# Pairs of x tiles read in 4 KB runs, with the tokens of a sequence stored even ones first

## The diff under test

A pair of x tiles (256 tokens) is read so that partition p takes rows 2p and 2p+1, two rows that are adjacent in memory. One tile of the pair then holds the even tokens, the other the odd ones, and a sequence lies as 16 columns in each of the two. The copies to rank order gather both halves, so that a sequence's tokens stand even ones first in `xx` and in everything behind it; the rows of the scattered output and the last stores put them back in order. Besides, the first window's products read `xx` at a constant address. The plan has one step more, which makes the token's number within its sequence for each partition.

```diff
+HALF_SEQ = T // 2
...
-PLAN_DIAG, PLAN_PLACE, PLAN_ALL = 11, 16, 19
+PLAN_DIAG, PLAN_PLACE, PLAN_ALL = 11, 16, 20
...
+        def sequence(row):
+            of = x_all.rearrange("p c (h m) -> p c h m", m=HALF_SEQ)
+            return of[:, :, bass.ds(row // T + row // (2 * P) * (P // HALF_SEQ), 2, P // HALF_SEQ), :]
+
+        def place_of(r):
+            return xx[:, :, (r + GAP) * T:(r + GAP) * T + T].rearrange("p c (h m) -> p c h m", m=HALF_SEQ)
...
-                eng.dma_start(out[bass.ds(at[s], T), :], o_tok[T * (j + s):T * (j + s) + T, t % NO, :]).then_inc(o_last, 16)
+                to = out[bass.ds(at[s], T), :].rearrange("(m e) d -> e m d", e=2)
+                eng.dma_start(to, o_tok[T * (j + s):T * (j + s) + T, t % NO, :]).then_inc(o_last, 16)
...
-                sp.dma_start(x_piece(k), x[P * i:P * i + P * n, :].rearrange("(t p) d -> p t d", p=P)).then_inc(x_in[k], 16)
+                two = x[2 * P * (i // 2):2 * P * (i // 2) + 2 * P, :].rearrange("(p e) d -> p e d", e=2)
+                sp.dma_start(x_piece(k), two[:, i % 2:i % 2 + n, :]).then_inc(x_in[k], 16)
...
-                at = (r + GAP) * T
-                pool.tensor_copy(xx[:, :, at:at + T], x_all[:, :, bass.ds(row[r], T)]).then_inc(ranks_by_pool, 1)
+                pool.tensor_copy(place_of(r), sequence(row[r])).then_inc(ranks_by_pool, 1)
...
-                at = (r + GAP) * T
-                act.activation(xx[:, :, at:at + T], x_all[:, :, bass.ds(row, T)], ACT.Copy).then_inc(ranks_by_act, 1)
+                act.activation(place_of(r), sequence(row), ACT.Copy).then_inc(ranks_by_act, 1)
...
+                moving = xx[:, c, GAP * T:GAP * T + n] if v == 0 else xx[:, c, bass.ds(at, n)]
                 return pe.matmul(banks(ob // 2)[:, ob % 2, 0:n], w_raw[:, item(v) % NW, c, P * ob:P * ob + P],
-                                 xx[:, c, bass.ds(at, n)], start=(c == 0), stop=(c == C - 1))
+                                 moving, start=(c == 0), stop=(c == C - 1))
...
+            dve.wait_ge(s_cols, 16)
+            step(dve.tensor_scalar(token[:, :], cst[:, P16:P16 + 1], 2.0, cst[:, ODD:ODD + 1], ALU.mult, ALU.add))
             dve.wait_ge(rows_ps_ready, 1)
-            dve.wait_ge(s_cols, 16)
-            dve.tensor_scalar(rows[:, :], rows_ps, cst[:, P32:P32 + 1], None, ALU.add).then_inc(rows_ready, 1)
+            settle()
+            dve.tensor_scalar(rows[:, :], rows_ps, token[:, :], None, ALU.add).then_inc(rows_ready, 1)
...
-                at = (r + GAP) * T
-                dve.tensor_copy(xx[:, :, at:at + T], x_all[:, :, bass.ds(row, T)]).then_inc(ranks_by_dve, 1)
+                dve.tensor_copy(place_of(r), sequence(row)).then_inc(ranks_by_dve, 1)
```

More of the change, by code:

```diff
@@ L101, in two_adapter_layers @@
         rows = sb("rows", [P, TILES], i32)
+        token = sb("token", [P, 1])
         odd_part = sb("odd_part", [P, TILES])
```

## The computation

```python
x = x + einsum('bsi,boi->bso', x, weight[adapter_ids])
base = einsum('bti,oi->bto', x, W) + b
h = einsum('bti,bir->btr', x, lora_As[adapter_mapping])
x = x + base + einsum('btr,bro->bto', h, lora_Bs[adapter_mapping]) * 2.0
```

## Baseline

| what | before |
|---|---|
| time, median of 3 (lowest to highest) | 153.38 us (153.2 to 153.47) |
| profiled execution, its own time | 153.56 us |
| profiled execution, span of the trace | 151.7 us |
| PE busy | 145.2 us (96%) |
| DVE / ACT / POOL busy | 52% / 30% / 38% |
| share of the chain that ended last: PE | 84% |
| share of that chain: DMA w_raw<-x | 6.0% |

### One profiled run, no edit

The page is one execution under the profiler, slowest core; times in us unless marked ns, Lnnn a source line. Parts: engine busy times, 40 slices in busy tenths (PEclk is TensorE's granted clock), DMA queues, the critical chain, the costliest instruction groups (busy, mean ns, idle before and its releaser), DMA issues.

```text
span 151.7 us, 2884 instructions
## 1 busy us (share of the span) xinstructions
PE 145.2 (96%) x938; PEld 131.3 (87%) x938; DVE 78.2 (52%) x175; ACT 44.8 (30%) x106; POOL 57.3 (38%) x102
## 2 busy tenths in 40 slices
PE   6999799999999999999999999999999999999990
PEld 5698689999898999999899998999898989898660
DVE  2655604549185366443842663556255525656831
ACT  3176801741055115220532153013202220314300
POOL 3000104302862393048504841487249026930400
PEclk9999999999999999999999999999999999999997
DMA  3999999969993767183918572758025011500322
GB/s 74 373 395 386 409 401 414 410 216 363 425 401 122 272 179 305 17 327 108 367 36 311 181 295 75 298 158 331 0 114 162 0 52 64 167 2 0 140 71 69
DMA packets 9055, 32.21 MB, mean 212 GB/s; under 512 B 1296, under 2 KB 1616, under 8 KB 6992
## 3 DMA queue, kind: packets, MB, share of 16 engines
q1 hardware_dynamic: 6160, 23.82, 42.2%
q0 software_dynamic: 2400, 7.87, 14.7%
q10 hardware_dynamic: 480, 0.33, 0.7%
HBM read 27.82 MB, written 4.19 MB: 211 GB/s over the span
## 4 chain that ended last, share of the span: by engine, by line
PE 84%; DMA 6%; DVE 3%; SPq 3%; issue 1%; ACT 0%; ACTq 0%
PE PA L486 45%; PE PB L525 8%; PE PB L526 8%; PE PB L527 8%; DMA w_raw<-x 6%; PE PB L536 4%; SPq L224 2%; PE PB L545 2%; PE PB L544 2%; PE PB L476 1%; DVE o_tok L730 1%; PE PA L436 1%; PE PA L525 1%; PE PA L527 1%; PE PA L526 1%
## 5 line engine op out<-in xcount | busy, mean ns | idle before, releaser
L486 PE MATMUL PA<-xx,w_raw 128*128 x512 | 71.2, 297 | 0.8 <-ACT xx L354 0.8
L486 PEld LDWEIGHTS PA<-xx,w_raw 128*128 128x128 f32 x512 | 69.2, 191 | 2.9 <-issue 1.2
L309 POOL DMA_INDIRECT out<-o_tok,rows x14 | 16.1, 1148 | 48.9 <-DVE o_tok L730 48.6
L690 DVE TENSOR_TENSOR xx<-PA,xx 128x256 f32 (+4 forms) x32 | 15.4, 481 | 30.7 <-PE PA L486 30.5
L304 POOL CAST a_parts<-a_slots 128x128 fp32r x64 | 21.8, 386 | 8.7 <-issue 8.7
L525 PE MATMUL PB<-w_hi,own 128*128 128x512 f32 x56 | 22.0, 393 | 0.0
L526 PE MATMUL PB<-w_lo,own 128*128 128x512 f32 x56 | 21.9, 391 | 0.0
L527 PE MATMUL PB<-w_hi,own 128*128 128x512 f32 x56 | 21.8, 389 | 0.0
L294 POOL DMA_INDIRECT b_raw<-lora_b,lora_rows x16 | 16.4, 1026 | 4.6 <-issue 4.6
L730 DVE TENSOR_TENSOR o_tok<-PB,bias_sb 128x512 f32<-128x512 f32 x14 | 9.6, 686 | 14.8 <-PE PB L545 14.7
L376 ACT ACTIVATE h_low<-PB 64x256 f32<-64x256 f32 x8 | 3.0, 381 | 46.7 <-PE PB L536 46.7
(11 more groups left out here) (98 smaller groups left out, 118.3 us busy)
## 6 DMA issues: line engine op xcount, KB each, us to landing
w_raw<-weights SPq DMA_DIRECT2D x15, 1024.0 KB, 6.1
w_raw<-x SPq DMA_DIRECT2D x7, 512.0 KB, 7.0
w_raw<-weights SPq DMA_DIRECT2D x4, 256.0 KB, 5.6
w_raw<-w SPq DMA_DIRECT2D x1, 1024.0 KB, 10.6
w_raw<-lora_a SPq DMA_DIRECT2D x1, 1024.0 KB, 12.8
w_raw<-x SPq DMA_DIRECT2D x2, 256.0 KB, 9.1
bias_sb<-bias SPq DMA_DIRECT2D x1, 256.0 KB, 13.5
b_raw<-lora_b,lora_rows POOLq DMA_INDIRECT x16, 5.5
```

Source lines behind the costliest of these rows:

```text
L309: pool.indirect_dma_start(out, bass.IndirectOffsetOnAxis(ap=rows[:, t:t + 1], axis=0), o_tok[:, t % NO, :], None).then_inc(o_out[t % NO], 16)
L486: return pe.matmul(banks(ob // 2)[:, ob % 2, 0:n], w_raw[:, item(v) % NW, c, P * ob:P * ob + P], xx[:, c, bass.ds(at, n)], start=(c == 0), ...
L690: dve.tensor_tensor(xx[:, obs, bass.ds(to, n)], banks(h)[:, :, 0:n], xx[:, obs, bass.ds(at, n)], ALU.add)\
```

## On the chip

Change in run time: +5.5%.

The changed kernel takes 162.01 us (median of six, 161.55 to 162.22) against 153.47 us for the kernel before (median of six, 153.20 to 153.68): 1.0551 times as long, with a 95% interval of 1.0532 to 1.0570. The span of the profiled execution grew from 151.7 to 160.0 us.

What follows compares the result with a forecast made beforehand. The prediction took the start to be bound by the loading of x, then TensorE to run nearly without idle time. Gains of 0.4 and 0.1 us less 0.25 lost gave 0.25 us faster, 153.1 us, range 152.5 to 153.7.

Steps and rivals of the forecast that it cites:

- the order of the output rows leaves the size of the stores as it was: At the output stores: their size stays the same despite the new row order, with no cost entered in the sum.
- The load of x in 4 KB runs: At the start: 3.67 MB of x move at 403 GB/s, taking 9.1 us in place of 9.5, about 0.4 us less.
- The constant address: First window: address arithmetic leaves TensorE's queue, giving back 0.1 of the 0.27 us between last needed copy and first product.
- The longer address arithmetic and the 16-element runs: Copies to rank order, behind the last turn: more register arithmetic and cut reads cost 0.25 us for first start and spacing.
- The small added VectorE step: On VectorE: the added step fits into a wait for TensorE, with no cost entered in the sum.
- the start, forecast 0.25 us earlier: Load of x through TensorE's first window: 0.4 and 0.1 us gained, 0.25 lost, so 0.25 us faster.
- it would reach the end: From the first window on: TensorE has next to no idle time, so the start's gain or loss arrives almost whole.
- The strongest way to the other side: At the start: 4 KB packets no faster, copies 0.5 us longer, time 153.8 us; slower by over 0.2% had chance 0.17.

## Review

### Why the prediction was wrong

The prediction was 153.1 us, 0.25 us faster; the kernel took 162.01 us, 8.5 us slower. The main cause is the shape of the eight last stores. The outermost extent of a DMA's pattern is the size of its first dimension. Written as "even rows, then odd rows", a store of 32 rows has an outermost extent of 2, and it is served by two DMA engines: all eight stores then pass in one band of 50 GB/s, and the stretch from the last addition to the end grew from 3.99 to 11.73 us. With nothing but these stores put back (and so their tokens unsorted), the changed kernel took 154.27 us, with 3.99 us in that stretch. With the extent made 4 (one execution; the tokens land in another order) the same bytes went at 101 GB/s, and with each store cut into two of 16 rows, still 4 KB apart, at up to 158 GB/s.

The step that failed was the sentence that the order of the output rows leaves the size of the stores as it was. The size is indeed the same: 32 rows of 2 KB, 64 KB a store. But the prediction went by their size alone and put the stores at nothing, and the cost, 7.74 us, lay in how many engines serve the pattern. The Trainium skill, "DMA: Bandwidth & Descriptors", section "Why a DMA increments its semaphore by 16 and not by 1", gives this as a rule: the number of engines of a DMA is the largest one, up to 16, that divides the slowest dimension larger than 1 of both its patterns, and stores from the sync and scalar queues take the lowest-numbered ones. The traces agree on the number, going by the completion writes (the small packets that report an engine's share as landed): two a store at extent 2, four at extent 4, sixteen at 16 and at 32. They are in line with the second half too: the stores of both queues together stay at 50 GB/s at extent 2, so they shared two engines and did not take four.

The steps at the start, one by one:

- The load of x in 4 KB runs was to give 0.4 us. It gave 0.47 us at the last turns of x and 0.54 us at the last write of the turned x: the queue moved 421 GB/s from 8 to 11 us in place of 396, more than the 403 that the estimate had set between the rates of 2 KB and 8 KB runs. In the four further traces with this load that write came 0.45 to 1.02 us earlier than before, at 416 to 421 GB/s. So the mechanism was right, and the size somewhat low.
- The constant address was to give 0.1 us of the 0.27 us between the last copy needed and the first product. That stretch is 0.09 us after, and 0.16 us where the addresses come from a table, so it gave 0.11 to 0.18 us. This held, or a little more.
- The longer address arithmetic and the 16-element runs were charged 0.25 us. From the last write of turned x to the first product took 1.17 us before and 2.08 us after, and 2.08 us in each of the three other traces with the divisions; with the runs kept and the block numbers read ready from a table it took 1.08 us. So the term was 1.0 us, four times what was charged, and it comes with the arithmetic: the index with its two divisions turned one register instruction of 46 ns into one of 267 ns and one of 40 ns ahead of each copy, while a copy itself went from 218 to 227 ns. The charge covers about one such address; VectorE has three in a row ahead of the first window (TensorE's first group of products on these copies).
- About 0.4 us of that 1.0 us is a gap: VectorE's third copy starts at 17.78 us, where the spacing of the first two (0.41 us) would give 17.36. With the addresses from the table there is a gap too, but behind the third copy (16.72 us, the next at 17.16, the later ones every 0.14 us), where the first window doesn't wait for it. So some 0.6 us of the term are the time of the address instructions, and 0.4 us come from a gap ahead of the last copy that the window needs. That it is the same gap, and stands earlier because the code of each copy is longer, is a guess that no run tested.
- The small added VectorE step was to cost nothing. It took 0.20 us, and behind it VectorE still waited 0.69 us for TensorE, where it had waited 0.73 us before. This held.
- So the start, forecast 0.25 us earlier, came 0.38 us later. In the three traces in which only the last stores were changed further, and the start was the same, it came 0.46 and 0.16 us later and 0.11 us earlier, as the load varied. That it would reach the end held in the main: the last addition came 0.56 us later, and 0.58, 0.30 and 0.50 us in those three. In the last of them the chain goes through the load of `lora_a`, which landed at 27.88 us and took the early start back. Of the 0.18 us between 0.38 and 0.56 the chain shows 0.2 us at one group of small products (1.16 us in place of 0.96 us); no run asked for its cause.

The strongest way to the other side had packets of 4 KB moving no faster and the copies, GpSimd's two above all, taking 0.5 us longer, with 153.8 us at the end. With the last stores alone put back the kernel took 1.0050 times the time of before, 154.27 us against 153.65. That is near the price it gave, but only half of its mechanism is seen: the packets did move faster, and the copy that the first window waited for was VectorE's third (until 18.01 us), not one of GpSimd's two (until 17.21 us). It left the end out as well.

Open: what VectorE's queue does in that gap (17.31 to 17.78 us in the kernel after), the profile doesn't show. Open too is a part of the time that lies outside the recorded span. The time exceeds the span by 2.04 to 2.21 us in all executions of the four kernels with the divisions, but by 1.79 to 1.98 us in the kernel before and by 1.78 to 1.97 us with the addresses from the table. So 0.2 us of the 0.6 us that are left with the stores put back came with the divisions without showing in the span, and no run asked why.

### What to carry to other kernels

Before reordering rows inside a DMA, look at the outermost extent of the new pattern: a store of 32 rows written as 2 x 16 had two completion writes in place of sixteen and went at 50 GB/s, and at the very end of a kernel nothing hides it. Cut it into pieces whose outermost extent is 16, and count the issues: here eight more of them cost 0.8 us. Index arithmetic with divisions in a run-time address is paid on the queue, ahead of the instruction that uses it and after its wait (here 0.31 us in place of 0.05 us for each of VectorE's copies). Where short copies stand in a row on the critical path, compute such numbers once in a table; here one more column of numbers in the plan brought the first window 0.99 us forward and the time down by 0.87 us.

### What the runs showed of the hardware that was not expected

- A 64 KB store took 0.32 us of SP's queue (median) at an outermost extent of 32, but 0.63 us at 2 and 0.65 us at 4; a 32 KB store at 16 took 0.32 us. The same section of the Trainium skill says that the issuing sequencer itself writes the completions of the engines left out; that this is what the 0.3 us went into is not shown here.
- One DMA engine carried 25 GB/s (50 with two, 101 with four), an estimate that counts engines by the completion writes. The full load of x in 4 KB runs at 421 GB/s would be 26 GB/s for each of sixteen.
- Runs of 4 KB came close to the rate of the longest ones: 421 GB/s from 8 to 11 us, where runs of 2 KB had 396. The last slices of the first 20 us, with weights, lie mostly at 414 to 426 GB/s in the kernel before and at 426 to 442 after.
